# A bf16 copy of the upper half of B, made in DRAM early and read back late

### Which function is being tuned?

```python
# layer 0
x = x + conv(_layernorm(x), K) + D * _layernorm(x)   # K from the state-space parameters, length 4096
# experts, on h = _layernorm(x); A [64,16,4096], B [64,4096,16]
scores = h @ Wr.T
gates  = softmax(top_k(scores, 16));  G = scatter(gates)         # [N, 64]
t = einsum('nd,krd->nkr', h, A) * G[:, :, None]                  # [N, 1024]
x = x + 2.0 * einsum('nkr,kdr->nd', t, B)
```

### What was edited?

Ahead of stage 1, GpSimd's queue loads rows 512 to 1023 of B in four pieces of 128 rows, cast to bf16, into two halves of `htl_b` (free until stage 2), and stores each piece into a new DRAM tensor `bt_bf`. The queue waits for each load before it issues the store of that piece, and for the store of two pieces before ahead of a load that overwrites it. In stage 2 VectorE waits for the four stores before it first writes `htl_b`. Ahead of stage 3 `Bt_hi` is loaded from `bt_bf`, so without a cast; the four loads are serial as before.

```diff
+    bt_bf = nc.dram_tensor("bt_bf", [512, DM], BF16, kind="Internal")
...
+    for c in range(4):
+        h = c % 2
+        if c >= 2:
+            P.wait("gpsimd", "bts", 16 * (c - 1))
+        P.dma("gpsimd", lambda e, c=c, h=h: e.dma_start(
+            out=htl_b.ap()[:, h * 4096:(h + 1) * 4096],
+            in_=bt_in.ap()[128 * (4 + c):128 * (5 + c), :]), "btc", serialize=False)
+        P.wait("gpsimd", "btc", 16 * (c + 1))
+        P.dma("gpsimd", lambda e, c=c, h=h: e.dma_start(
+            out=bt_bf.ap()[128 * c:128 * (c + 1), :],
+            in_=htl_b.ap()[:, h * 4096:(h + 1) * 4096]), "bts", serialize=False)
 
     for s in range(NS1):
...
+            if s == 0 and kr == 4:
+                P.wait("vector", "bts", 64)
             P.wait("vector", "t_h")
...
     P.wait("gpsimd", "t_h", 32)
+    P.wait("gpsimd", "bts", 64)
     for kb in range(4, 8):
         P.dma("gpsimd", lambda e, kb=kb: e.dma_start(
             out=Bt_hi.ap()[:, (kb - 4) * DM:(kb - 3) * DM],
-            in_=bt_in.ap()[128 * kb:128 * (kb + 1), :]), "bhi")
+            in_=bt_bf.ap()[128 * (kb - 4):128 * (kb - 3), :]), "bhi")
```

More of the change, by code:

```diff
@@ L209, in build_nc @@
                "bhi", "x2h", "x2l", "t_a1", "v_a1", "s_sco", "t_sco", "v_sq",
-               "gq", "t_gr", "s_gp", "v_ht", "xfl", "yd", "t_o", "v_y"):
+               "gq", "t_gr", "s_gp", "v_ht", "xfl", "yd", "t_o", "v_y",
+               "btc", "bts"):
         P.sem(_n)
```

### What does the profiler show before the change?

The page is one execution under the profiler, slowest core; times in us unless marked ns, Lnnn a source line. Parts: engine busy times, 40 slices in busy tenths (PEclk is TensorE's granted clock), DMA queues, the critical chain, the costliest instruction groups (busy, mean ns, idle before and its releaser), DMA issues.

```text
span 1450.6 us, 13339 instructions; the slowest of 8 cores (1431.6 to 1450.6 us)
## 1 busy us (share of the span) xinstructions
PE 987.8 (68%) x3837; PEld 392.4 (27%) x3837; DVE 455.4 (31%) x954; ACT 194.0 (13%) x402; POOL 178.8 (12%) x221
## 2 busy tenths in 40 slices
PE   1655347568668668346288767768876945999996
PEld 0133132112112112112133322323332412444442
DVE  2022125248337339312403222222212002444432
ACT  1300013332342342000100010010001000000000
POOL 6700000440440444000000000000000000000000
PEclk9855557789878879668697778878878976999999
DMA  7300005946747327997100030030006058788876
GB/s 119 139 0 1 7 1 203 293 172 189 246 145 210 110 87 179 184 248 230 58 0 1 1 116 1 0 116 0 1 0 116 0 149 239 251 281 270 264 266 252
DMA packets 28977, 186.60 MB, mean 129 GB/s; under 512 B 7976, under 2 KB 8745, under 8 KB 12906
## 3 DMA queue, kind: packets, MB, share of 16 engines
q1 hardware_dynamic: 9274, 84.52, 17.5%
q0 software_dynamic: 12720, 34.11, 13.8%
q10 hardware_dynamic: 6912, 67.11, 12.2%
HBM read 119.15 MB, written 83.89 MB: 140 GB/s over the span
## 4 chain that ended last, share of the span: by engine, by line
PE 36%; DMA 29%; DVE 11%; issue 9%; POOL 5%; another core or an unknown queue 4%; ACT 3%; DVEq 1%; ACTq 0%; POOLq 0%; SPq 0%
PE psA L1021 14%; DMA XF<-xsp_f 11%; DMA xsp_b<-U 6%; DMA U<-u_in 6%; POOL sqs L272 3%; DMA Bt_hi<-bt_in 3%; PE ps L828 3%; PE psA L1131 2%; PE psA L985 2%; DMA y_out<-XF 2%; DVE sqs L822 2%; PE psX L875 2%; PE psA L711 1%; DVE cvt L727 1%
## 5 line engine op out<-in xcount | busy, mean ns | idle before, releaser
L1021 PE MATMUL psA<-X,At_sb 128*128 128x512 bf16 x896 | 221.5, 410 | 0.0
L272 POOL TENSOR_TENSOR sqs<-ubf 128x512 bf16<-128x512 bf16 x128 | 131.0, 1054 | 47.7 <-PE ps L277 30.3
L1131 PE MATMUL psA<-htl_a,Bt_lo 128*128 128x512 bf16 x496 | 127.3, 379 | 4.2 <-DVE XF L1138 4.0
L1138 DVE SCALAR_TENSOR_TENSOR XF<-psA,XF 128x512 f32<-128x512 f32 x124 | 85.4, 691 | 134.0 <-PE psA L1131 94.9
L1131 PE MATMUL psA<-htl_b,Bt_hi 128*128 128x512 bf16 x496 | 127.3, 379 | 0.0
L1021 PEld LDWEIGHTS psA<-X,At_sb 128*128 128x128 bf16 x896 | 92.1, 104 | 122.4 <-issue 34.8
L264 PE MATMUL ps<-ubf,sumw 128*128 128x512 bf16 x128 | 61.7, 482 | 72.1 <-ACT ubf L259 72.1
L711 PE MATMUL psA<-ln1w,cm_T 128*128 128x512 bf16 x320 | 94.9, 396 | 0.0
L732 DVE TENSOR_TENSOR U<-U,cvt 128x512 f32<-128x512 f32 x128 | 89.9, 702 | 13.7 <-DVE cvt L727 0.5
L259 ACT CAST ubf<-U 128x512 bf16<-128x512 f32 x128 | 73.0, 616 | 156.7 <-PE ps L264 45.3
L727 DVE TENSOR_TENSOR cvt<-psA,Rb 128x512 f32<-128x512 f32 x128 | 87.6, 684 | 8.9 <-PE psA L717 8.9
(11 more groups left out here) (241 smaller groups left out, 718.1 us busy)
## 6 DMA issues: line engine op xcount, KB each, us to landing
U<-u_in SPq DMA_DIRECT2D x16, 2048.0 KB, 9.1
xsp_f<-U ACTq DMA_DIRECT2D x16, 2048.0 KB, 12.7
XF<-xsp_f SPq DMA_DIRECT2D x32, 1024.0 KB, 7.8
y_out<-XF ACTq DMA_DIRECT2D x32, 1024.0 KB, 7.3
xsp_b<-U POOLq DMA_DIRECT2D x16, 1024.0 KB, 12.8
X<-xsp_b SPq DMA_DIRECT2D x3, 4096.0 KB, 13.9
At_sb<-at_in POOLq DMA_DIRECT2D x32, 256.0 KB, 39.2
X<-xsp_b SPq DMA_DIRECT2D x2, 2048.0 KB, 15.3
```

The source lines that it names most:

```text
L272: P.op("gpsimd", lambda e, b=b, q=q, w=w: e.tensor_mul(sqs.ap()[:, q * 512:(q + 1) * 512], UBF.ap()[:, w * 512:(w + 1) * 512], UBF.ap()[:, ...
L1021: P.op("tensor", lambda e, kr=kr, db=db, pb=pb, xb=xb: e.matmul(psA.ap()[:, pb * 512:(pb + 1) * 512], At_sb.ap()[:, db * 1024 + kr * 128:d ...
L1131: P.op("tensor", lambda e, d=d, kbo=kbo, kb=kb, pb=pb, s1=s1, bt=bt: e.matmul(psA.ap()[:, pb * 512:(pb + 1) * 512], bt.ap()[:, kbo * DM + ...
L1138: P.op("vector", lambda e, dd=dd, pb=pb, xf=xf: e.scalar_tensor_tensor(xf.ap()[:, dd * 512:(dd + 1) * 512], psA.ap()[:, pb * 512:(pb + 1) ...
```

### What were the times without the change?

| | us |
|---|---|
| median of 2 runs (1441.28 to 1450.01) | 1445.64 |
| profiled execution, its time | 1452.16 |
| profiled execution, its span on the slowest core | 1450.6 |
| TensorE busy in the span (matmuls) | 987.8 |
| VectorE / ScalarE / GpSimd busy | 455.4 / 194.0 / 178.8 |

### What was expected?

The prediction took two waits to decide: the serial cast loads of B's upper half near the end, and GpSimd's queue ahead of stage 1's squares. Its sum, -14 + 22 = +8 us on 1445.6, gave 1453 us, range 1434 to 1470.

### Faster or slower?

New time over old: 1.0225, so slower.

The change makes the kernel slower: 1476.55 us median (11 runs) against 1443.04 us for the kernel before (10 runs), about 33 us. The medians take in all runs; the ratio, 1.0225 with a 95% interval of 1.0191 to 1.0259, leaves out three in a slower state of the chip (1508.00 us before, 1526.12 and 1550.78 after). So the loss is clear of the noise, and whether it is over 2% is not. The profiled execution took 1484.06 us, with a span of 1482.5 us on its slowest core, core 7; before, the slowest was core 5 with 1450.6 us.

What follows compares the result with a forecast made beforehand.

Steps and rivals of the forecast that it cites:

- the side: Whole kernel: slower with the change, by +8 us on 1445.6.
- The gain: Before stage 3: four uncast loads of B's upper half take 30 us for 43.4, saving some 14 us.
- The path of the loss: Stage 1: four loads delay GpSimd's first spill; it lands in 8 to 15 us, then squares start, ScalarE and TensorE waiting.
- the length of the hold: Ahead of stage 1: four copy loads of 11 to 14 us each keep GpSimd until 270 to 282 us.
- The step that hung on it: Stage 1: squares start 14 to 31 us later; running in order, some 22 us of it stays.
- -14 + 22: Whole kernel: 14 us saved on the uncast loads plus 22 us lost in stage 1, +8 us in sum.
- The way to the other side: Copy loads land in 10 us each, stage 1's later slack absorbs the slip: 1433 us; no separate chance given.

### Why the prediction fell short: the side was right, the size of the hold was not

**The main cause.** The copy's four loads, each waited for, stand on GpSimd's queue ahead of the first bf16 spill and of the squares of the next token group. They held that queue until 305.7 us; the squares began 47.1 us late (310.6 us against 263.5, mean of eight cores); ScalarE, TensorE and VectorE stopped until they came, and 44.2 us of it were still there when stage 2 began. Where the copy's loads were replaced by 35 tiny ones that moved almost no bytes but held the queue, the time grew with the start of the squares, 79.6 us for 78.9. With the copy alone, and B's upper half read back from f32 as before, the kernel took 1488.54 us against 1442.81. With the copy made on the same queue in an idle stretch of stage 2 the kernel took 1428.66 us. So the copy in that place costs some 46 us, and the uncast read back gives 12 to 14 back.

The order on the queue passes the hold on; the traffic beside the copy sets how long the hold is. With as much traffic from another queue and GpSimd left free, the squares began on time (264.0 us) and the kernel took 1458.16 us, 15.3 more than before; 9.7 of these were there when stage 2 began, after a wait for a late u load that this run's own order made. An estimate of the shares: in the idle stretch of stage 2 GpSimd waited 43.4 us for the four loads, here 77.2, so with the loads as fast as there the squares would have begun some 34 us sooner. No run made them faster in this place.

The Trainium skill, "DMA: Bandwidth & Descriptors", section "Anatomy of one DMA — SWDGE (gpsimd) path", states that DMA engines don't wait on semaphores, and that a wait happens on the issuing sequencer before dispatch. The trace agrees: GpSimd sat idle 77.2 us for the four landings, some 60 of them with a spill ready to be issued.

**The gain: right.** The prediction put each uncast load at 7 us and the saving at 14 us. The loads took 5.89 to 8.55 us, the stretch fell from 43.4 to 28.9 us, and the kernel with the copy moved to the idle stretch was 14.2 us faster than the kernel before. Without the read back the change took 1488.54 us, so there it gave 12.0. What follows did pass most of the saving on.

**The path of the loss: right.** The prediction named the chain: the queue held, the first spill issued late and waited for (8 to 15 us said, 8.6 measured), the squares, and then the engines that take their work in program order.

**The step that failed: the length of the hold, "each takes 11 to 14 us, so GpSimd is free at 270 to 282".** This is the term for the copy's four loads of B. They took 13.92, 23.82, 22.54 and 16.86 us, 19.3 on average, and GpSimd was free at 305.7. The estimate set one B load (5.5 us of all engines) beside one u load (5.7), so 4 x 11.2 = 45 us of engine time. The trace has 72.5 us of it in the 82 us: 34.0 for the copy's loads and its stores, 27.8 for the u loads and 10.7 for two f32 spills. Against the estimate that is 10.7 more for the spills, which it left out, 12.0 more for the copy and 5.0 more for the u loads. What part of the 12.0 is the copy's own stores, also left out, and what part dearer loads, the rows don't tell: one such load alone, in the idle stretch of stage 2, took 7.9 us of all engines' time and not 5.5. There GpSimd waited 10.1 to 12.0 us for each of the four loads.

The Trainium skill, "DMA: Bandwidth & Descriptors", section "Issuing engines are not separate DMA queues", says that DMAs that the scalar, sync or gpsimd engine starts run on the same 16 DMA engines and interleave. The trace agrees: beside the copy, a 2 MB u load took 19.5 us (median), where the kernel before has a median of 10.6 in the same 82 us, with 7.88 for the first, which ran alone.

**The step that hung on it: "I expect most of it, some 22 us, to stay".** Of a slip of 14 to 31 us the prediction kept 22, the middle. That most of the slip stays was right; the 22 was too small because the slip was. The slip was 47.1 us and nearly all stayed: 44.2 us at the start of stage 2 and 43.6 at the first load of the upper half. Stage 1 shows no slack behind the squares: on the slowest cores the first squares start 49.4 us late and those of the next sixteen blocks 49.7, at 347.10 us for 297.43. With the measured terms in place of -14 + 22 the sum would have been +45.7 - 14.2 = +31.5 us; the change measured +33.5.

**The way to the other side**, a time of 1433 us, supposed loads of 10 us and later slack in stage 1. Loads of 10.1 to 12.0 us came where nothing else moved, in stage 2; beside the u loads and spills they did not occur. Moved there, the copy gave that outcome, 1428.66 us, with no slack of stage 1 needed.

**Open.** In the two profiles the mean of the cores ends only 23.7 us later, the slowest core 31.9; stage 3 differs from core to core, and no run took that apart. A copy behind the first spills and squares, but still in stage 1, wasn't tried.

### What carries over to other kernels?

Before a prefetch with waits is put on a queue, look on that queue's own timeline for the next thing it must issue, and for who waits for that: here a hold that put the squares off by 78.9 us cost 79.6, because a whole stage hung on them. To size the hold, add up the engine time of everything that moves in the stretch, the new stores and the old spills included, and not only the largest neighbour. A place that looks free because it is early need not be: here the same copy cost 46 us at 224 us, with the queue needed and the DMA engines some 88% busy, and nothing that shows at 690 us, with the queue idle and nothing else moving.

### What did the runs show that was not expected?

- A cast load from f32 to bf16 that writes 1 MB took 10.3 us with no other transfer beside it, and 9.8 to 11.8 us beside loads of 1 MB in stage 3. Uncast, 1 MB took 5.9 to 8.6 us beside the same loads. Of all engines' time the load with a cast took 5.5 us per MB written beside these loads, and 7.5 alone; without the cast it was 2.5 beside them. So a price of this kind moves with the company: 5.5 was not a safe figure for another stretch, and no run shows why it is higher alone.
- In the run with 35 loads of one row, each of 16 KB of f32, GpSimd waited 1.8 to 2.3 us for each once the DMA engines were quiet, but 3.4 to 9.8 us for each of the first eight, beside u loads and spills. So even a tiny waited transfer is no short wait in a busy stretch, and the hold of 115 us was 35 longer than planned.
